# Unread identity products in eight waits of TensorE, in a four-layer graph network kernel

## The chip, the cores and the metric

The kernel runs on the 8 NeuronCores of one Trainium2 chip. The batch of 128 graphs is cut into 8 shards of 16, and no core talks to another. The metric is the device time of the slowest core, in microseconds, as the median of several runs. The kernel before takes 377.94 us (three runs, 377.45 to 378.15).

## The reference

The input x is 128 graphs x 128 nodes x 256 features in float32, with one 128 x 128 adjacency mask for all. Four layers follow each other, each of the form `x = x + layer(relu(layernorm(x)), adj)`:

```
layer 0: o = relu(h W1 + b1); graph attention without mask (512 wide), elu, + o;
         o = relu(. W2 + b2); graph attention with mask (256 wide), elu, + o, relu
layer 1: four-head graph attention with mask: softmax(leaky_relu(f1_i + f2_j)) (x W), elu
layer 2: four-head dot-product attention with q, k, v, masked softmax, output projection
layer 3: softmax(leaky_relu((x W1)(x W2)^T), mask) (x W3), relu
```

A graph attention computes h = x W, two dot products of each row of h with a vector, the matrix of their sums through a leaky relu, a softmax over a row, and the product of that matrix with h.

## The kernel before, in words

A core handles its 16 graphs as 8 units of 2 (u = 0 to 7), with 256 rows (T) a unit. Every unit passes layer 0 (jobs named `xt`, `m1`, `h1`, `s1`, `p1`, `v1`, `m2`, `h2`, `s2`, `p2`, `v2`, `y0`), layer 1 (jobs `1x` to `1v`), layer 2 (`2x` to `2y`) and layer 3 (`3x` to `3y`). Up to three units are in layer 0 at once and others in later layers, so the units overlap like a pipeline; at its start and its end few units are under way.

All orders are written out by hand. Each engine's program is one list of calls: `xt(0); m1(0, 0); ...` in the TensorE block, and such lists for ACT, DVE and POOL. Nothing is moved at run time. An engine waits on semaphores, each of which another engine counts up.

The 8 PSUM banks are shared by a written plan, `BANK_JOBS`: one text a bank, and in it the jobs that use the bank, one after the other, as name:unit:part. `claim(name, u, k)` in the TensorE block waits until the job before it in its bank has been taken by its readers, and returns the bank. After the claim a job waits for its inputs and then issues its matmuls, the first of them with `start=True`, so that it overwrites what the bank held.

Products in high precision are made of three: a float32 operand is split into a high and a low part, and L393, L394 and L395 (function `three`) are its three pairings: high x high, high x low and low x high. So ACT writes the high part of a tile (for instance L698 `a_in_hi`, L775 `b_in_hi_lo`, L837 `c_in_hi`) and DVE then the low part (L1000 `a_in_lo`, L1090, L1166 `c_in_lo`). A projection waits for both. Transposes are products with the identity (L404), and the attention's probabilities pass from ACT (exp) by DVE (reciprocal) and POOL (L1264, L1274, L1303: times the inverse sum) to such a transpose, then by ACT (L736, L811, L860) back to SBUF.

The end of the program belongs to units 5 to 7: `x_c(5)` (job 3x:5:0), `h_c(5)` (3h:5:0), the transposes `bx(7, 2)` of `bt_last`, `g_c(5)`, the query and key projections of unit 7, its scores, `bp(7, 2, 0)` (job 2p:7:0) and `bp(7, 2, 1)`, `p_c(5)`, `v_l2(7)` (L603), `y_c(5)` (L652), `y_l2(7)`, and then the layer 3 jobs of units 6 and 7. ACT's L832 is the high part of `v_l2`'s result, one a unit, ACT's L759 the relu of `m2`, and L736 the copy of the transposed probabilities of `p1` or `p2`.

At the start `warm` already issues 12 + 8 products of the identity into bank 7 (L448) while the first x and weight are still on their way.

Of the kernel before, what the change touches and what calls it, by code (L numbers as in the profile page):

```python
# [39 lines left out]
)  # L40


def gnn_stack_kernel(nc, ins, out):
# [7 lines left out]
    P = 128  # L51
# [14 lines left out]
    with ctx:  # L66
        def sb(name, shape, dt=f32):
            return ctx.enter_context(nc.sbuf_tensor(name, shape, dt))
# [31 lines left out]
        ident = sb("ident", [P, P])  # L100
# [160 lines left out]
        bank_of, before = {}, {}  # L261
        for i, jobs in enumerate(BANK_JOBS):
            previous = None
            for text in jobs.split():
                name, u, k = text.split(":")
# [4 lines left out]
        def at(u, n, k):  # L270

            return u * n + k + 1
# [4 lines left out]
        def taken(name, u, k=0):  # L277
            return J[name].taken, at(u, J[name].n, k)
# [14 lines left out]
        def staged(*parts):  # L293
# [6 lines left out]
                  ("w_h3", h3_w, staged(c3[0]))]  # L300
        w_plan = [(name, w, st, sem(name + "_loaded")) for name, w, st in w_plan]
        SPLIT = {name: i + 1 for i, (name, _, _, _) in enumerate(w_plan)}

        right_small = sb("a_right", [P, FC * 2 * HEADS])
# [10 lines left out]
        with nc.Block() as block:  # L315
# [57 lines left out]

            @block.tensor
            def _(pe):
                def claim(name, u, k=0):

                    job = before[name, u, k]
                    if job:
                        pe.wait_ge(*taken(*job))  # L380
                    return bank_of[name, u, k]

                def need_split(u, name):
# [49 lines left out]
                def fold(u, j):  # L433
                    left, st, right, right_st, w, kc, dc, n, loaded = f_plan[j]
                    psum = claim("fold", 0, j)
                    pe.wait_ge(loaded, 16 * (1 + len(st)))
                    for k in range(kc):
                        for d in range(dc):
                            last = nc.tensor.matmul(psum[:, k * n:(k + 1) * n], stage_rows(st, d, dc)[:, k * P:(k + 1) * P],
                                                    cols(right_st, dc)[:, d, :], start=d == 0, stop=d == dc - 1)  # L440
                    last.then_inc(J["fold"].full, 1)
# [9 lines left out]
                def xt(u):  # L451
                    psum = claim("xt", u)
                    if u == 0:
                        pe.wait_ge(ident_ready, 2)
                    pe.wait_ge(S["axn_ready"], at(u, 1, 0))
                    transposes(psum, [axn(u)[:, g, c * P:(c + 1) * P] for c in range(FC) for g in range(G)]).then_inc(J["xt"].full, 1)

                def m1(u, j):
                    psum = claim("m1", u, j)
                    pe.wait_ge(*taken("xt", u))  # L460
                    need_split(u, "w_mlp1")
                    project(psum, mlp1_w, pair(a_in, u), FC, (2 * j, 2 * j + 1)).then_inc(J["m1"].full, 1)
# [895 lines left out]
```

## Time and profile before

| | |
|---|---|
| median of the runs | 377.94 us (377.45 to 378.15, 3 runs) |
| profiled execution | 377.17 us |
| its span on the slowest core (5) | 375.4 us |
| spans of the eight cores | 374.1 to 375.4 us |
| TensorE busy | 337.2 us, 90% |
| DVE busy | 290.2 us, 77% |
| ACT busy | 267.7 us, 71% |
| POOL busy | 115.2 us, 31% |
| chain that ended last | PE 42%, DVE 26%, ACT 23%, issue 4%, POOL 4% |

The profiled execution's own time is a little longer than its span, since a launch has work around it. Shares of busy time are means over a long steady middle, a start in which the weights arrive, and an end in which one unit after the other runs out. The page cuts the span into 40 slices of about 9.4 us; a line of tenths for each engine shows how busy it was, and the line PEclk how much of TensorE's full clock was granted.

### The profile page before, as it was taken

What the parts mean: (1) busy time and instruction counts of PE and PEld (TensorE: products, weight loads), DVE (VectorE), ACT (ScalarE), POOL (GpSimd) and SP (SyncE); (2) the same over time, 40 slices, a digit from 0 to 9 for tenths busy, and PEclk for the clock granted to TensorE, in tenths of its full rate; (3) what the DMA queues carried; (4) which work ended last, traced back from release to release, by engine and by line L of the source; (5) the groups of instructions that cost most, each with busy time, mean ns of one, the idle gap of its engine ahead of it and who ended that gap; (6) DMA issues with size and microseconds to landing.
All of it is one profiled execution on the core that took longest, in us unless ns stands there. A gap on an engine that the chain in (4) does not pass through costs nothing.

```text
span 375.4 us, 7284 instructions; the slowest of 8 cores (374.1 to 375.4 us)
## 1 busy us (share of the span) xinstructions
PE 337.2 (90%) x2536; PEld 304.4 (81%) x2536; DVE 290.2 (77%) x775; ACT 267.7 (71%) x772; POOL 115.2 (31%) x154
## 2 busy tenths in 40 slices
PE   7698997799979989999999899999899889967874
PEld 7686986788868978898899889888898878856663
DVE  4688998998899599899797996788997858462342
ACT  2647766779759969966978789559959859615333
POOL 2002202061151353525113324144351653340231
PEclk9899899999999999999999999999999999989699
DMA  7885100000000000000000000000000000000001
GB/s 185 219 222 168 31 28 0 3 0 2 1 3 3 0 2 2 1 3 0 2 0 3 3 28 2 0 2 29 3 2 17 13 3 29 2 28 2 14 15 56
DMA packets 10787, 10.50 MB, mean 28 GB/s; under 512 B 2176, under 2 KB 9728, under 8 KB 10752
## 3 DMA queue, kind: packets, MB, share of 16 engines
q1 hardware_dynamic: 10752, 10.04, 9.7%
q8 instruction: 21, 0.34, 0.4%
q14 instruction: 14, 0.11, 0.1%
HBM read 7.94 MB, written 2.10 MB: 27 GB/s over the span
## 4 chain that ended last, share of the span: by engine, by line
PE 42%; DVE 26%; ACT 23%; issue 4%; POOL 4%; POOLq 0%; DVEq 0%; ACTq 0%
PE bank L393 9%; PE bank L394 8%; PE bank L395 8%; ACT bz_even L802 4%; PE bank L404 4%; ACT bz_odd L802 3%; DVE a_in_hi_float L1022 3%; PE bank L568 2%; PE bank L448 2%; DVE a_in_lo_float L1022 2%; POOL b_rs L1251 2%; PE bank L488 2%; DVE b_st L973 1%; ACT o L706 1%; DVE a_mid_lo L1006 1%
## 5 line engine op out<-in xcount | busy, mean ns | idle before, releaser
L1264 POOL TENSOR_TENSOR az<-az,a_inv 128x256 f32<-128x256 f32 x16 | 10.3, 641 | 70.7 <-DVE a_inv L1038 70.6
L1274 POOL TENSOR_TENSOR bz_even<-bz_even,b_inv 128x512 f32<-128x512 f32 x16 | 17.5, 1091 | 31.6 <-DVE b_inv L1124 21.6
L393 PE MATMUL bank<-fc_w_hi,a_mid_hi 128*128 128x512 f32 x64 | 25.6, 401 | 0.0
L394 PE MATMUL bank<-fc_w_lo,a_mid_hi 128*128 128x512 f32 x64 | 25.0, 390 | 0.0
L395 PE MATMUL bank<-fc_w_hi,a_mid_lo 128*128 128x512 f32 x64 | 25.0, 390 | 0.0
L393 PE MATMUL bank<-a_in_hi,mlp_w_hi 128*128 128x256 f32 x64 | 19.7, 308 | 3.9 <-DVE a_in_lo L1000 3.9
L1274 POOL TENSOR_TENSOR bz_odd<-bz_odd,b_inv 128x512 f32<-128x512 f32 x12 | 13.4, 1124 | 24.4 <-DVE b_inv L1120 21.2
L393 PE MATMUL bank<-a_mid_hi,mlp_w_hi 128*128 128x256 f32 x64 | 18.9, 295 | 1.4 <-DVE a_mid_lo L1058 1.4
L715 ACT ACTIVATE ah<-bank 128x512 f32<-128x512 f32 x16 | 9.7, 605 | 13.3 <-PE bank L395 13.2
L394 PE MATMUL bank<-a_in_lo,mlp_w_hi 128*128 128x256 f32 x64 | 18.7, 292 | 0.0
L395 PE MATMUL bank<-a_in_hi,mlp_w_lo 128*128 128x256 f32 x64 | 18.6, 291 | 0.0
L394 PE MATMUL bank<-a_mid_lo,mlp_w_hi 128*128 128x256 f32 x64 | 18.1, 282 | 0.0
L395 PE MATMUL bank<-a_mid_hi,mlp_w_lo 128*128 128x256 f32 x64 | 18.1, 282 | 0.0
L488 PE MATMUL bank<-apt,ah 128*128 128x128 f32 x128 | 17.5, 289 | 0.2 <-issue 0.2
L706 ACT ACTIVATE o<-bank,mlp_b 128x256 f32<-128x256 f32 x32 | 13.5, 484 | 5.1 <-PE bank L395 4.9
L488 PEld LDWEIGHTS bank<-apt,ah 128*128 128x128 f32 x128 | 16.4, 202 | 0.8 <-issue 0.6
L393 PEld LDWEIGHTS bank<-a_in_hi,mlp_w_hi 128*128 128x128 f32 x64 | 12.9, 201 | 4.6 <-DVE a_in_lo L1000 4.4
L1045 DVE SCALAR_TENSOR_TENSOR o<-bank,o 128x512 f32<-128x512 f32 x24 | 16.3, 681 | 0.0
L1006 DVE TENSOR_TENSOR a_mid_lo<-o,a_mid_hi 128x512 fp32r<-128x512 f32 x16 | 13.2, 836 | 4.0 <-ACT a_mid_hi L711 3.9
L1022 DVE SCALAR_TENSOR_TENSOR a_in_lo_float<-ah,fc_a 128x512 f32<-128x512 f32 x16 | 11.8, 736 | 5.5 <-ACT ah L715 5.3
L1249 POOL TENSOR_TENSOR b_ve<-b_mv,eps_t 128x2 f32<-128x2 f32 x16 | 4.2, 266 | 37.9 <-DVE b_mv L977 37.9
L730 ACT ACTIVATE az<-az,a_max 128x128 f32<-128x128 f32 x32 | 12.7, 402 | 3.8 <-DVE a_max L1034 3.8
(426 smaller groups left out, 1393.7 us busy)
## 6 DMA issues: line engine op xcount, KB each, us to landing
x<-in_x SPq DMA_DIRECT2D x8, 256.0 KB, 4.2
out<-x SPq DMA_DIRECT2D x8, 256.0 KB, 2.3
bz_even<-in_w_mlp SPq DMA_DIRECT2D x1, 512.0 KB, 5.2
bpt_even<-in_w_fc SPq DMA_DIRECT2D x1, 512.0 KB, 7.0
bpt_odd<-in_w_fc SPq DMA_DIRECT2D x1, 512.0 KB, 9.5
fc_a<-in_a_fc SPq DMA_DIRECT2D x1, 512.0 KB, 10.9
bt_odd<-in_w_mlp SPq DMA_DIRECT2D x1, 512.0 KB, 11.2
c<-in_w_hand SPq DMA_DIRECT2D x1, 256.0 KB, 11.2
```

The lines of the kernel that those rows point to most:

```text
L393: nc.tensor.matmul(psum, lhs[0], rhs[0], start=start, stop=False)
L394: nc.tensor.matmul(psum, lhs[0], rhs[1], start=False, stop=False)
L395: return nc.tensor.matmul(psum, lhs[1], rhs[0], start=False, stop=stop)
L404: last = nc.tensor.transpose(psum[:, i * P:(i + 1) * P], s, ident[:, :])
L488: last = nc.tensor.matmul(psum[:, i * T + g * N:i * T + (g + 1) * N], ah[u % A_UNITS][:, g, c * P:(c + 1) * P], apt[u % A_UNITS][:, g * N: ...
L706: last = nc.scalar.activation(o1[u % A_UNITS][:, m, :], bank("m1", u, j)[:, i * T:(i + 1) * T], ACT.Relu, bias=mlp1_b[:, m:m + 1])
L730: last = nc.scalar.activation(z, z, ACT.Exp, bias=a_max[u % A_UNITS][:, g:g + 1], accum_out=a_sum[u % A_UNITS][:, g:g + 1])
L802: last = nc.scalar.activation(bz[bs(u)][:, g, h * N:(h + 1) * N], src[:, h * N:(h + 1) * N], ACT.Exp, bias=b_max[bs(u)][:, g, h:h + 1], sc ...
L1006: nc.vector.tensor_tensor(a_mid[1][u % A_UNITS][:, r, :], o1[u % A_UNITS][:, r, :], a_mid[0][u % A_UNITS][:, r, :], ALU.subtract).then_inc ...
L1022: last = nc.vector.scalar_tensor_tensor(out=aE(u, k)[:, 0:a.shape[2]], in0=h, scalar=1.0, in1=a[:, k, :], op0=ALU.mult, op1=ALU.mult, accu ...
L1045: nc.vector.scalar_tensor_tensor(out=aR(u, k % 2), in0=bank(name, u, j)[:, :], scalar=0.0, in1=aR(u, k % 2), op0=ALU.max, op1=ALU.add).the ...
L1274: nc.gpsimd.tensor_tensor(z, z, spread(b_inv[bs(u)][:, g, :]), ALU.mult).then_inc(S[f"b{l}_norm"], 1)
```

## The change

A table `IDLE_PRODUCTS` names eight jobs, each with a number. `claim` looks the job up: after the wait for the bank, and ahead of the job's waits for its inputs, it issues that many 128 x 128 x 128 products of the identity with itself into the first 128 columns of the claimed bank. Nothing reads them, and the job's own first matmul overwrites them. In all 51 products are added (4, 9, 6, 6, 7, 11, 6 and 2). No wait, no order and no other instruction is changed.

```diff
+IDLE_PRODUCTS = (
+    "m1:0:0:4 m1:1:0:9 p1:0:0:6 3x:5:0:6 3h:5:0:7 2p:7:0:11 3h:6:0:6 3p:6:0:2"
+)
             def _(pe):
+                idle_products = {}
+                for text in IDLE_PRODUCTS.split():
+                    name, u, k, n = text.split(":")
+                    idle_products[name, int(u), int(k)] = int(n)
+
                 def claim(name, u, k=0):
 
                     job = before[name, u, k]
                     if job:
                         pe.wait_ge(*taken(*job))
+                    for _ in range(idle_products.get((name, u, k), 0)):
+                        nc.tensor.matmul(bank_of[name, u, k][:, 0:P], ident[:, :], ident[:, :], start=True, stop=True)
                     return bank_of[name, u, k]
```

## Rows read from the trace of the kernel before

**Rows 1.** The page: the span, and the granted clock in 40 slices.

```profile
span 375.4 us, 7284 instructions; the slowest of 8 cores (374.1 to 375.4 us)
...
PEclk9899899999999999999999999999999999989699
```

**Rows 2.** Busy time by stretch, core 5: stretch, length, engines (instructions), clock, DMA, GB/s.

```profile
16.41:19.50 3.09, 3.09 (x14) 3.09 (x15) 2.06 (x2) 2.18 (x4) 0.00 (x0) 0.50 0.79 166
...
37.00:40.00 3.00, 3.00 (x13) 2.82 (x13) 2.35 (x7) 1.75 (x4) 0.00 (x0) 0.50 0.34 87
...
333.60:336.90 3.30, 3.24 (x16) 2.98 (x15) 1.40 (x3) 1.20 (x2) 1.86 (x2) 0.50 0.00 0
...
347.30:354.00 6.70, 5.78 (x29) 4.26 (x30) 1.27 (x5) 3.28 (x10) 1.91 (x3) 0.50 0.00 0
```

**Rows 3.** The same view of core 6, its early part.

```profile
12.00:40.00 28.00, 23.24 (x138) 20.02 (x137) 22.93 (x57) 20.42 (x44) 2.20 (x3) 1.00 0.70 189
```

**Rows 4.** Timeline of TensorE, core 5, 2.3:5.6 and 6.3:8.45: start, us, instructions, idle before.

```profile
1.85 4.00 PE L448 MATMUL bank<-ident 128*128 128x128 f32 x17 [1.85 <-POOL pow_t L1243]
...
6.09 2.40 PE L448 MATMUL bank<-ident 128*128 128x128 f32 x20
```

**Rows 5.** Timeline of TensorE, core 5: jobs behind six of the waits.

```profile
16.41 0.58 PE L393 MATMUL bank<-a_in_hi,mlp_w_hi 128*128 128x256 f32 x1 [2.48 <-DVE a_in_lo L1000]
...
34.98 0.41 PE L404 MATMUL bank<-ident,az 128*128 128x128 f32 x2 [1.81 <-POOL az L1264]
...
329.97 0.63 PE L404 MATMUL bank<-ident,c 128*128 128x128 f32 x4 [1.78 <-DVE c L982]
...
332.61 0.36 PE L393 MATMUL bank<-h_w_hi,c_in_hi 128*128 128x256 f32 x1 [2.01 <-DVE c_in_lo L1166]
...
347.71 1.09 PE L404 MATMUL bank<-ident,bz_last 128*128 128x128 f32 x4 [2.90 <-POOL bz_last L1274]
...
368.90 0.41 PE L404 MATMUL bank<-ident,c 128*128 128x128 f32 x2 [0.80 <-POOL c L1303]
```

**Rows 6.** Timeline of ACT, core 5.

```profile
8.96 0.60 ACT L698 ACTIVATE a_in_hi<-bank 128x512 fp32r<-128x512 f32 x1 [1.47 <-PE bank L404]
...
35.42 0.39 ACT L736 ACTIVATE apt<-bank 128x256 f32<-128x256 f32 x1 [0.41 <-PE bank L404]
...
47.74 0.84 ACT L759 ACTIVATE o<-bank,mlp_b 128x256 f32<-128x256 f32 x2 [0.93 <-PE bank L395]
...
324.09 0.59 ACT L832 ACTIVATE b_in_hi_lo_even<-bank 128x512 fp32r<-128x512 f32 x1
```

**Rows 7.** Timeline of ACT, core 6, the same instructions.

```profile
8.65 0.60 ACT L698 ACTIVATE a_in_hi<-bank 128x512 fp32r<-128x512 f32 x1 [2.20 <-PE bank L404]
...
34.38 0.39 ACT L736 ACTIVATE apt<-bank 128x256 f32<-128x256 f32 x1 [0.42 <-PE bank L404]
...
45.32 0.84 ACT L759 ACTIVATE o<-bank,mlp_b 128x256 f32<-128x256 f32 x2 [1.22 <-PE bank L395]
...
321.65 0.59 ACT L832 ACTIVATE b_in_hi_lo_even<-bank 128x512 fp32r<-128x512 f32 x1
```

**Rows 8.** Timeline of ACT, core 3, its first L698.

```profile
9.66 0.60 ACT L698 ACTIVATE a_in_hi<-bank 128x512 fp32r<-128x512 f32 x1 [3.05 <-PE bank L404]
```

**Rows 9.** Timeline of DVE, core 5, late.

```profile
332.97 1.68 DVE L982 TENSOR_SCALAR bt_last<-x,b_mv,b_rs 128x256 f32<-128x256 f32 x2 [0.51 <-POOL b_rs L1251]
```

**Rows 10.** Timeline of TensorE, core 5, late.

```profile
322.67 1.09 PE L603 MATMUL bank<-bpt_even,b_even 128*64 128x128 f32 x16
...
337.68 0.28 PE L393 MATMUL bank<-b_in_hi_lo_last,q_w_hi 128*128 128x256 f32 x1
...
349.11 1.09 PE L404 MATMUL bank<-ident,bz_last 128*128 128x128 f32 x4 [0.32 <-POOL bz_last L1274]
...
350.98 1.98 PE L603 MATMUL bank<-bpt_last,b_last 128*64 128x128 f32 x16 [0.20 <-ACT bpt_last L811]
```

## The prediction

> **What bounds the kernel now.** The first lines of the page come first [rows 1]: a span of 375.4 us on the slowest core, 374.1 to 375.4 over the eight. The PEclk line stands at 9 nearly everywhere and falls to 8 or 6 only in slices 2, 5, 36 and 38, near the start and in the last eighth, which is where the eight places lie. The busy times by stretch then show where: on core 5 TensorE was granted 0.50 in 16.4 to 19.5, 37 to 40, 333.6 to 336.9 and 347.3 to 354 [rows 2], that is 1.2 GHz instead of 2.4. Each fall comes after TensorE had stood idle: before 16.41 for 2.48 us, before 34.98 for 1.81, before 329.97 and 332.61 for 1.78 and 2.01, before 347.71 for 2.90 [rows 5]. The idle time is not to be had, since TensorE waits there for DVE, ACT or POOL. What can be had is the speed of the matmuls behind it, where TensorE sets the end.
>
> The second reading is core against core, since the cores run the same program and differ in the falls. Core 6 keeps 1.00 from 12 to 40 us [rows 3]. So the price of the two early falls can be measured instead of argued.
>
> **What is added.** 51 products of the identity, each of which the trace shows as two records. The warm-up products at the kernel's start are the same instruction, and they show both levels [rows 4]: 17 records in 4.00 us, less some 0.4 for the length of the last, which is 0.21 a record and 0.43 a product at the low one, and 20 in 2.40, less the 0.28 of the last, which is 0.11 a record and 0.22 a product at the high one. That the spacing halves while nothing but these products runs says that they raise the clock, and so that they should be able to hold it.
>
> **Does a product delay the work behind it?** A place costs nothing while its products end before the awaited semaphore. At the high level: 9 products, 2.0 us against 2.48 of idle; 6, 1.3 against 1.81; 6, 1.3 against 1.78; 7, 1.6 against 2.01; 11, 2.5 against 2.90; 2, 0.4 against 0.80 [rows 5]. The other two places (4 products at m1:0:0 and 6 at 3h:6:0) repeat the pattern. Each begins under the tail of the last real matmul, so about 0.5 us of true idle stays in front of each job. The bank they write was claimed, and the job's first matmul starts its sum afresh: no new wait. They read the identity, which nobody writes. I take 0. The other end: if all ran at the low level, 0.43 each, they would take 21.9 us, of which about 6 would stand beyond the waits (for the nine, 3.9 against 2.5; for the eleven, 4.7 against 2.9, and so on).
>
> **What is removed, place by place.**
> First low stretch: ACT's first L736 runs at 35.42 on core 5 and 34.38 on core 6; of these 1.04 us core 5 was 0.31 behind at its first L698 already (8.96 against 8.65) [rows 6, 7]. 0.73 us remain for the fall. Its 14 matmuls took 3.09 us [rows 2], and at twice the clock half of that, 1.5 us, goes; so 0.73 is what the waits for the weights behind it let through. Bounds 0 to 1.5.
> Second: from that L736 to the first L759, 12.32 us on core 5, 10.94 on core 6, so 1.38 us. Bounds 0 (DVE is nearly full there) to 1.5, half of 3.00 us [rows 2].
> Are these kept to the end? From the first L759 to the seventh L832 core 5 takes 276.35 us and core 6 276.33 [rows 6, 7]. The lead is passed on whole through the middle, by every engine alike.
> Third: work up to 334.65 is hidden, since the transposes at 334.8 need the bt_last that DVE writes until 332.97 + 1.68 [rows 9]. From there to the query projection at 337.68 [rows 10] TensorE does 4 transposes and 12 matmuls in 2.9 us, mostly low. At the high level they would take 1.9; and the chain by ACT and DVE to the lower half, which that projection needs, gains only on its transposes. I take 0.9. Bounds 0.4 to 1.5.
> Fourth: the second group of 4 transposes takes 1.09 us low [rows 10] against 0.63 high (at 329.97 [rows 5]), 0.46 us; then v_l2(7), 1.98 us low (350.98) against 1.09 high for the same 16 records (322.67) [rows 10], 0.89. ACT, DVE and the output projection follow in one chain. 1.35 us. Bounds 0 to 1.8.
> Sum on core 5: 0.73 + 1.38 + 0.9 + 1.35 = 4.4 us, span 371.0.
>
> **Slowest of eight.** A core is slow afterwards by when its first x arrives. Core 3's first L698 is at 9.66 [rows 8], 0.70 behind core 5's. Such a core has no more luck with the clock to make it up, so I add 0.7: span 371.7, 3.7 less. The profiled execution took 377.17 for its 375.4, 1.77 around it, so the profiled execution becomes 373.5. The median of the runs shown is 377.94, 0.77 above the profiled one. With that, 374.3.
>
> **Rivals.**
> A. The last fall moves and stays. After the 11 products TensorE still stands idle for 0.6 us before 347.71, then between the two groups of transposes for about 0.9 (they begin at 347.71 and 349.11, and at the high level take 0.63 [rows 5, 10]), and again twice before 350.98 [rows 10]: some 2.2 us in pieces. On core 5 the clock fell after one gap of 1.81, and core 6 kept it behind the same gap, so it can go either way. If it falls at 350, v_l2(7) and what follows run low: 0.9 to 1.35 us on that core, time 375.2 to 375.7. For it: one of eight cores is enough, if it is the slowest. Against it: it need not be the slowest. It decides at the moment at which the fall comes, before or after 351.
> By the Trainium skill (TensorE: Matmul & The Clock Gate, Part 4: PE-mode transpose), transposes don't count for the clock as other matmuls do, and between 347.7 and 350.4 TensorE does nothing but transposes; by that rule this fall is the likely one and the time is rival A's. No row here tells transposes from other matmuls in this.
> B. The early lead is not taken over: behind a filled wait some DVE or DMA wait, hidden now, ends last. Then only 0.9 + 1.35 remain, less 0.7 or not: 375.7 to 376.4. Against it stands core 6.
> C. The products don't hold the clock, too short or too thin: nothing gained, and nothing lost if they still run high: 377.9. Against it stands the warm-up.
> D. Slower: a place is reached with the clock already low. It decides where an earlier gap lets the clock fall before the products begin. Then each costs 0.43, and the eleven before bp(7,2,0) alone delay the transposes by 4.7 - 2.9 = 1.8 us, the nine by 1.4, all places 6 at most: without the gain 379.3 to 384. Against it: on core 5 the clock was at the high level when each of the long waits began, but for the two around 330 to 333, which are filled themselves.
>
> **Chances.** Forecast 0.50, A 0.32, B 0.07, C 0.07, D 0.04. This kernel's measurement tells about 0.2% from no change, 0.76 us. Faster than 377.18: the forecast, A and B, 0.89; within: C, 0.07; slower: D, 0.04. The range: 4.4 us without the penalty for a late x, and half a microsecond more for cores that pay both early falls and a late x now, gives 373.0; A with the low ends of the third and second stretch gives 376.2. That leaves C, D and a little of each side out.
>
> **What would show it.** PEclk at 9 in slices 2, 5, 36 and 38; in the stretches of [rows 2], 1.00 on every core, perhaps but for one after 350. Idle in front of the eight jobs 0.5 to 0.7 us each, none zero. First L736 to first L759 near 10.9 us on all cores, to the seventh L832 unchanged at 276.3. Spans of the cores ordered by their first L698. Products spaced 0.11 a record everywhere; a spacing of 0.21 in any place is D. Wrong would be: a fall in the same stretches in spite of the products (C), L759 later than 10.9 behind L736 with the clock high (B), or 350 to 354 still at 0.50 (A).

## The result: 374.7 us, 0.8% less, and what the profile after shows

The changed kernel takes 374.69 us in the median of 9 runs (373.94 to 378.56), the kernel before 378.16 in 9 runs beside it. The ratio is 0.992 (95% interval 0.989 to 0.995); it weighs all runs and isn't the quotient of the two medians, which is 0.991. The profiled execution took 374.29 us. Now and then a run of any of these kernels falls into a slower state, with all cores of one die at a lower clock (one of the nine of the kernel before, 396.13 us), and such runs are left out of all medians, ratios and spans here.

The page of the kernel after, its first line and the granted clock in 40 slices:

```profile
span 372.3 us, 7482 instructions; the slowest of 8 cores (370.4 to 372.4 us)
...
PEclk9999999999999999999999999999999999999899
```

Three of the four dips of [rows 1] are gone; the one in slice 38 is shallower and not gone. The view of the cores says on whom it falls: span and mean granted clock of each core of the kernel after.

```profile
core 0: 371.6 us, clock 1.000
core 1: 372.4 us, clock 0.995
...
core 3: 371.7 us, clock 0.999
core 4: 371.9 us, clock 1.000
core 5: 372.3 us, clock 0.995
...
core 7: 370.4 us, clock 0.999
```

(Core 2 took 370.7 us and core 6 371.6.) Cores 1 and 5 are the two slowest, and they are the two with the low clock. Now TensorE's timeline on core 1 of the kernel after (start, length, instruction, idle before and its releaser). The products are L392, and the kernel's other lines stand 12 further down than before.

```profile
16.91 0.39 PE L405 MATMUL bank<-a_in_hi,mlp_w_hi 128*128 128x256 f32 x1 [0.47 <-DVE a_in_lo L1012]
...
34.68 0.44 PE L416 MATMUL bank<-ident,az 128*128 128x128 f32 x2 [0.37 <-POOL az L1276]
...
328.12 0.66 PE L416 MATMUL bank<-ident,c 128*128 128x128 f32 x4 [0.34 <-DVE c L994]
328.61 1.73 PE L392 MATMUL bank<-ident 128*128 128x128 f32 x14
330.76 0.38 PE L405 MATMUL bank<-h_w_hi,c_in_hi 128*128 128x256 f32 x1 [0.42 <-DVE c_in_lo L1178]
...
333.05 0.63 PE L416 MATMUL bank<-ident,bt_last 128*128 128x128 f32 x4 [0.61 <-DVE bt_last L994]
...
342.21 2.62 PE L392 MATMUL bank<-ident 128*128 128x128 f32 x22
345.17 0.66 PE L416 MATMUL bank<-ident,bz_last 128*128 128x128 f32 x4 [0.34 <-POOL bz_last L1286]
346.65 0.63 PE L416 MATMUL bank<-ident,bz_last 128*128 128x128 f32 x4 [0.82 <-POOL bz_last L1286]
347.65 0.41 PE L416 MATMUL bank<-ident,c 128*128 128x128 f32 x2 [0.37 <-POOL c L1315]
348.06 1.79 PE L615 MATMUL bank<-bpt_last,b_last 128*64 128x128 f32 x16
349.78 2.07 PE L664 MATMUL bank<-c 128*128 128x256 f32 x4
```

Where [rows 5] had 2.48, 1.81, 1.78, 2.01 and 2.90 us of idle time, there are 0.47, 0.37, 0.34, 0.42 and 0.34 now. Each of these batches of products ends before the awaited signal, so none of them delays its job. 14 records in 1.73 us and 22 in 2.62, less 0.28 for the length of the last, are 0.11 a record: the high level. The last two lines are the fall that is left. The same two on core 0, in the same view:

```profile
347.78 0.41 PE L416 MATMUL bank<-ident,c 128*128 128x128 f32 x2 [0.38 <-POOL c L1315]
348.19 1.09 PE L615 MATMUL bank<-bpt_last,b_last 128*64 128x128 f32 x16
349.21 1.13 PE L664 MATMUL bank<-c 128*128 128x256 f32 x4
```

16 records in 1.09 against 1.79, four in 1.13 against 2.07. The busy time by stretch gives the clock of core 1 there (columns as in [rows 2]):

```profile
348.10:351.80 3.70, 3.70 (x21) 2.96 (x22) 0.69 (x1) 0.98 (x2) 0.00 (x0) 0.54 0.00 0
```

So the 3.0 us between core 5 before (375.4) and core 1 after (372.4) can be added up. First the marks, on ACT's timeline of core 1 after, which answer [rows 6] (line numbers are 12 up: the L832 of [rows 6] is L844 here, and this kernel's L832 is the query's copy):

```profile
9.48 0.60 ACT L710 ACTIVATE a_in_hi<-bank 128x512 fp32r<-128x512 f32 x1 [2.38 <-PE bank L416]
...
35.16 0.39 ACT L748 ACTIVATE apt<-bank 128x256 f32<-128x256 f32 x1 [0.36 <-PE bank L416]
...
46.14 0.84 ACT L771 ACTIVATE o<-bank,mlp_b 128x256 f32<-128x256 f32 x2 [1.22 <-PE bank L407]
...
322.32 0.59 ACT L844 ACTIVATE b_in_hi_lo_even<-bank 128x512 fp32r<-128x512 f32 x1
...
336.88 0.84 ACT L832 ACTIVATE bt_last<-bank,q_b 128x256 f32<-128x256 f32 x2 [1.19 <-PE bank L407]
...
349.89 0.60 ACT L844 ACTIVATE b_in_hi_lo_last<-bank 128x512 fp32r<-128x512 f32 x1 [1.40 <-PE bank L615]
```

The last two of these marks on core 5 of the kernel before, which [rows 6] doesn't show (its L820 is the query's copy):

```profile
339.31 0.84 ACT L820 ACTIVATE bt_last<-bank,q_b 128x256 f32<-128x256 f32 x2 [0.83 <-PE bank L395]
...
352.99 0.60 ACT L832 ACTIVATE b_in_hi_lo_last<-bank 128x512 fp32r<-128x512 f32 x1 [1.79 <-PE bank L603]
```

| from mark to mark, us | before, core 5 | after, core 1 | after, core 0 |
|---|---|---|---|
| start to first high part of x | 8.96 | 9.48 | 9.70 |
| to first copy of `apt` | 26.46 | 25.68 | 25.68 |
| to first relu of `m2` | 12.32 | 10.98 | 10.98 |
| to seventh high part of `v_l2` | 276.35 | 276.18 | 276.08 |
| to the query's copy, unit 7 | 15.22 | 14.56 | 14.56 |
| to `v_l2(7)`'s high part | 13.68 | 13.01 | 12.32 |
| to DVE's last sum | 18.89 | 19.22 | 18.85 |
| to the end | 3.52 | 3.29 | 3.43 |
| span | 375.4 | 372.4 | 371.6 |

By line, from the first column to the second: +0.52, -0.78, -1.34, -0.17, -0.66, -0.67, +0.33, -0.23. The fall that is left costs core 1 against core 0 0.69 + 0.37 = 1.06 us.

### The profile page after: what moved, and what is told of

The parts are those of the page before. It is cut to its first block, busy times and chain, and to the rows that moved or that the text cites. A ratio compares the mean times of both kernels' runs of the same rounds, so it can differ in the third digit from the quotient of the medians.

```text
span 372.3 us, 7482 instructions; the slowest of 8 cores (370.4 to 372.4 us)
## 1 busy us (share of the span) xinstructions
PE 344.4 (93%) x2638; PEld 312.2 (84%) x2638; DVE 289.7 (78%) x775; ACT 266.9 (72%) x772; POOL 115.3 (31%) x154
## 4 chain that ended last, share of the span: by engine, by line
PE 40%; DVE 26%; ACT 24%; issue 5%; POOL 4%; POOLq 0%; DVEq 0%; ACTq 0%
PE bank L405 8%; PE bank L407 7%; PE bank L406 7%; ACT bz_even L814 4%; PE bank L416 4%; ACT bz_odd L814 3%; DVE a_in_hi_float L1034 3%; PE bank L580 2%; PE bank L460 2%; POOL b_rs L1263 2%; DVE a_in_lo_float L1034 2%; ACT o L718 1%; PE bank L615 1%; PE bank L664 1%; DVE b_st L985 1%
## 5 line engine op out<-in xcount | busy, mean ns | idle before, releaser
L405 PE MATMUL bank<-fc_w_hi,a_mid_hi 128*128 128x512 f32 x64 | 25.7, 402 | 0.4 <-DVE fc_w_lo L930 0.4
L500 PE MATMUL bank<-apt,ah 128*128 128x128 f32 x128 | 16.3, 277 | 0.2 <-issue 0.2
L1057 DVE SCALAR_TENSOR_TENSOR o<-bank,o 128x512 f32<-128x512 f32 x24 | 16.3, 681 | 0.0
L500 PEld LDWEIGHTS bank<-apt,ah 128*128 128x128 f32 x128 | 15.4, 191 | 0.8 <-issue 0.6
L1034 DVE SCALAR_TENSOR_TENSOR a_in_hi_float<-ah,fc_a 128x512 f32<-128x512 f32 x16 | 14.5, 908 | 0.0
```

The lines of the kernel that those rows point to most:

```text
L405: nc.tensor.matmul(psum, lhs[0], rhs[0], start=start, stop=False)
L500: last = nc.tensor.matmul(psum[:, i * T + g * N:i * T + (g + 1) * N], ah[u % A_UNITS][:, g, c * P:(c + 1) * P], apt[u % A_UNITS][:, g * N: ...
L1034: last = nc.vector.scalar_tensor_tensor(out=aE(u, k)[:, 0:a.shape[2]], in0=h, scalar=1.0, in1=a[:, k, :], op0=ALU.mult, op1=ALU.mult, accu ...
L1057: nc.vector.scalar_tensor_tensor(out=aR(u, k % 2), in0=bank(name, u, j)[:, :], scalar=0.0, in1=aR(u, k % 2), op0=ALU.max, op1=ALU.add).the ...
```

## The experiments

Twelve kernels ran, in three sets, each on one chip with the kernel before beside it: early3 to plus_two, change_again to over16, own_sem to lean6. The kernel before took 378.2 us in the first and second set (slowest core 376.4, middle core 375.3 to 375.4) and 378.8 in the third (377.0, 375.4). "Slowest core" and "middle core" are medians over the runs: of the largest span, and of all spans. The middle core shows what a change does to the schedule, the slowest what is paid. For the change itself, in its nine runs, they are 372.8 and 371.9.

**early3**, the first three places alone.

```diff
-    "m1:0:0:4 m1:1:0:9 p1:0:0:6 3x:5:0:6 3h:5:0:7 2p:7:0:11 3h:6:0:6 3p:6:0:2"
+    "m1:0:0:4 m1:1:0:9 p1:0:0:6"
```

> Only the first three places keep their products (m1:0:0, m1:1:0, p1:0:0). Theory (the products hold TensorE's clock, and each stretch counts by itself): the low stretches at 16 to 40 us are gone, those at 330 to 354 stay as before. On a core that had both early ones 0.8 + 1.35 us go, so the time is about 2.1 us under the kernel before, 0.994 of it; L736 to L759 takes 10.95 us on all cores and the late pieces stay at 7.5 or 8.5 us (c_in_lo to the query copy) and 5.06 (second norm to v_l2's high part). Rival (the early lead is lost again in the middle where DVE is full): under 0.5 us, 0.999.

376.76 us, ratio 0.997 (0.996 to 0.999), middle core 373.8: 1.5 us where 2.1 were forecast. The early lead is there in full. On core 5 the first relu of `m2` comes at 45.23, 2.51 before [rows 6]'s, of which 0.41 is an earlier x. But the late part is another than before. Core 3 of this kernel, TensorE's timeline:

```profile
330.20 0.55 PE L405 MATMUL bank<-h_w_hi,c_in_hi 128*128 128x256 f32 x1 [2.01 <-DVE c_in_lo L1178]
...
332.90 1.05 PE L416 MATMUL bank<-ident,bt_last 128*128 128x128 f32 x4
```

and its busy time by stretch:

```profile
329.30:336.10 6.80, 5.90 (x28) 5.93 (x29) 3.12 (x7) 1.20 (x2) 3.66 (x5) 0.51 0.00 0
```

The low stretch covers the whole of `h_c(5)`, the transposes and `g_c(5)`, 6.8 us where core 5 before had 3.3 [rows 2]. From the seventh high part to the query's copy cores 3, 4 and 5 of this kernel take 16.3 us against 15.22. The kernel before had a core like that too: core 6, which keeps the clock early [rows 3]. Its busy time by stretch:

```profile
329.30:336.10 6.80, 5.92 (x28) 5.95 (x29) 3.10 (x6) 1.20 (x2) 3.64 (x5) 0.51 0.00 0
```

It too takes 16.3 us (321.65 to 337.94). The prediction read core 6 only up to 321.65 and so missed that. Cores 0, 1 and 7 fall once more at 357 to 361, with clocks of 0.57 to 0.63 in that stretch. Cores 3, 4 and 5 are those of early3 that come first to the seventh high part (321.4 to 321.7), and like core 6 before they pay for it. But the time of arrival alone doesn't decide it: core 1 of early3 comes at 321.74 and takes 15.2, and in the kernel before core 0 comes at 323.08 and takes 16.2, core 2 at 323.00 and takes 15.3. What is shown is that a core with the early lead meets the same late waits with another pattern of low stretches, and that part of the lead is given back there.

**late5**, the other five alone.

```diff
-    "m1:0:0:4 m1:1:0:9 p1:0:0:6 3x:5:0:6 3h:5:0:7 2p:7:0:11 3h:6:0:6 3p:6:0:2"
+    "3x:5:0:6 3h:5:0:7 2p:7:0:11 3h:6:0:6 3p:6:0:2"
```

> Only the last five places keep their products. Theory: early stretches as before (L736 to L759 12.3 us on most cores), late ones gone but for one on some cores; 0.67 + 1.34 us go, less 1.07 where the clock falls in v_l2(7): 1 to 2 us, 0.995 to 0.997. Together with the kernel of the early three it makes the whole gain of the change, about 3.1 us. Rival (late stretches were hidden by ACT and POOL): under 0.5 us.

375.60 us, 0.994 (0.992 to 0.995), middle core 373.05, 2.25 us less. The first early fall is there on all eight cores and the second on cores 1, 2 and 6 (12.3 us from `apt` to `m2`; 10.9 on the others). In 328 to 338 the clock is 1.00, at 349 cores 5 and 7 fall. The two halves add up: 0.3% and 0.6% against the change's 0.8%.

**one_each**, every place kept, one product in each.

```diff
-    "m1:0:0:4 m1:1:0:9 p1:0:0:6 3x:5:0:6 3h:5:0:7 2p:7:0:11 3h:6:0:6 3p:6:0:2"
+    "m1:0:0:1 m1:1:0:1 p1:0:0:1 3x:5:0:1 3h:5:0:1 2p:7:0:1 3h:6:0:1 3p:6:0:1"
```

> One product in each of the eight places instead of 4, 9, 6, 6, 7, 11, 6, 2. Theory (it is the clock, so enough of the wait must be filled): the low stretches are where they were and the time is that of the kernel before, 0.999 to 1.001. Rival (a product just before the job helps by itself, by its weights or its instructions being at hand, whatever the clock does): most of the 3 us gain is there with eight products. Second rival (any matmul in the gap is enough to hold the clock): the low stretches vanish with one product each.

377.79 us, 0.999 (0.998 to 1.000), middle core 375.0: nothing that can be told from no change. So it is the filling of the waits that brings the gain and not an instruction there. One place is an exception. TensorE on core 0 of this kernel:

```profile
31.80 0.38 PE L392 MATMUL bank<-ident 128*128 128x128 f32 x2
33.68 0.44 PE L416 MATMUL bank<-ident,az 128*128 128x128 f32 x2 [1.50 <-POOL az L1276]
...
34.70 1.96 PE L500 MATMUL bank<-apt,ah 128*128 128x128 f32 x16
```

1.50 us of idle instead of 1.81, and on all eight cores `apt` to `m2` is 11.0 us: the second early fall is gone with one product. On core 0 the first fall is missing too, and its seventh high part comes at 321.57. From there to the query's copy it takes 16.1 us: the long stretch again, and 1 us of the lead is gone. Cores 2, 3 and 5 take 16.1 there as well. So the 1.3 us of the second fall are gained, but most of it is given back in the late part: the middle core ends 0.3 under the kernel before's 375.3.

**plus_two**, the change and two more places, the second `bp(7, 2)` (gap 0.82) and 3p:5:0.

```diff
-    "m1:0:0:4 m1:1:0:9 p1:0:0:6 3x:5:0:6 3h:5:0:7 2p:7:0:11 3h:6:0:6 3p:6:0:2"
+    "m1:0:0:4 m1:1:0:9 p1:0:0:6 3x:5:0:6 3h:5:0:7 2p:7:0:11 3h:6:0:6 3p:6:0:2 2p:7:1:3 3p:5:0:1"
```

> The change with two more places: 3 products ahead of bp(7,2,1) (2p:7:1), where TensorE waited 0.82 us, and 1 ahead of p_c(5) (3p:5:0), where it waited 0.37. Theory (the last fall, at 348 us on two of eight cores, comes from the pieces of idle time that the change leaves around 345 to 348): no core falls there, second norm to v_l2's high part takes 3.72 us on all cores, and the slowest core gains up to 1.07 us on the change: 0.989 of the kernel before. Rival (the fall comes because TensorE does nothing but products with the identity and transposes there, which count for little): the fall stays on about a quarter of the cores and the time is that of the change, 0.992. Slower than the change if a product overruns: by 0.2 at each place at most.

No fall on any of the eight cores in the profile, and the middle core is at 371.2, the best so far. Yet the time is 375.98, 0.993 (0.991 to 0.995), as single cores are late: 7 of 48 spans stand over 1.5 us above the middle (4 of the 7 have a mean clock of 0.994 or 0.995 as well). The profiled execution has one, core 7 with 374.2 at clock 1.000. DVE's timeline there:

```profile
29.08 0.17 DVE L976 TENSOR_SCALAR q_b<-q_b 128x2 f32<-128x2 f32 x1 [3.83 <-DMA o_b<-in_b_o]
```

The first instruction of `input_consts` waits 3.83 us for a bias, `o_b`, that it doesn't read: six small loads share one semaphore. Nothing of the products is near it.

**change_again**, the change once more beside the next three.

> The change itself once more, on the chip that the next three share, to compare with: 0.992 of the kernel before, a middle core at 371.9, the slowest at 372.8 or, where one core waits for constants, 374 to 376.

374.49 us, 0.991 (0.988 to 0.994), slowest core 372.7, middle core 371.9: as the first time. In the profile cores 1, 2 and 3 fall, at 347.7. Over both sets 2 to 5 of the eight cores have a mean clock under 0.997 in 14 of the 16 runs, and one in the other two. They end 1.1 us after the rest in the mean, 0.75 in the median, and in 13 of the 16 runs the slowest core is one of them. In four of the 13 that core is at 374.9 to 376.7, 3 us and more above the middle, so the fall of about 1 us isn't the whole of its delay.

**consts_later**, plus_two with the wait on `o_b` moved behind DVE's first `inverse`.

```diff
-                input_consts(0); dots(0, 0, 1); diag(0, 0); dots(1, 0, 0); less_max(0, 0); a_stats(2); weight_lo(0, 4); inverse(0, 0)
+                dots(0, 0, 1); diag(0, 0); dots(1, 0, 0); less_max(0, 0); a_stats(2); weight_lo(0, 4); inverse(0, 0); input_consts(0)
```

> The change with the two more places, and on DVE input_consts(0) moved from ahead of dots(0,0,1) to behind inverse(0,0), some 7 us later. Theory (the cores that end 2 to 4 us behind the others wait on DVE for the landing of the last small constant, o_b, and everything of unit 0 stands behind that wait): no core is more than 1 us above the middle one, the slowest core at about 371.8 to 372.3 and the time 373.7 to 374.2, 0.988 of the kernel before; the 1.5 us of DVE work that now stand in a fuller stretch cost 0 to 0.6. Rival (the stragglers have another cause, as the landing of x or of the weights): as many of them as with the two more places, 375 to 376.

374.88 us, 0.991 (0.988 to 0.995). Only 2 of 56 spans are far above the middle, against 7 of 48, which is too few to settle the matter, and the middle itself goes up by 1.05 to 372.25: behind `inverse` DVE is full, and `apt` to `m2` becomes 12.2 us.

**before_consts**, the same move in the kernel before.

> The kernel before with that move of input_consts(0) alone, no products. Theory: 0.997 to 1.001, since a late constant is mostly hidden there, h1(0,1) coming 0.8 us later with the clock low. Rival (the move is a gain of its own of 1 us or more): 0.997 or less, and then what the moved kernel gains over the change isn't the stragglers' alone.

379.29 us, 1.004 (1.001 to 1.007), middle core 1.1 later. The move costs the same in the kernel before, which the expectation missed.

**over16**, 16 products ahead of the first `bp(7, 2)` instead of 11, more than the wait holds.

```diff
-    "m1:0:0:4 m1:1:0:9 p1:0:0:6 3x:5:0:6 3h:5:0:7 2p:7:0:11 3h:6:0:6 3p:6:0:2"
+    "m1:0:0:4 m1:1:0:9 p1:0:0:6 3x:5:0:6 3h:5:0:7 2p:7:0:16 3h:6:0:6 3p:6:0:2"
```

> The change with 16 products instead of 11 ahead of bp(7,2,0): 5 more, 0.22 us each, 1.1 us against the 0.35 us of idle that the eleven leave. Theory (a product beyond the wait delays the job one for one): the transposes start 0.75 us later against the end of the scores, and the middle core and the time grow by 0.5 to 0.75 us, to 0.994; the gap of 0.82 before the second group shrinks, which may keep the clock up on a core where it fell. Rival (the products pass behind the wait for nothing, since the job's own matmuls overtake them or the chain by ACT and POOL is later anyway): the time of the change.

373.77 us, 0.991 (0.988 to 0.994); slowest core 371.9, 0.8 less than change_again's, middle core 371.2, 0.7 less. It was expected to cost 0.5 to 0.75 us, and by the spans it gained as much; by the ratio it can't be told from change_again's 0.991, as 5 of its 88 spans are late (373.7 to 376.1). TensorE on core 1 of over16:

```profile
341.74 3.74 PE L392 MATMUL bank<-ident 128*128 128x128 f32 x32
345.32 0.60 PE L416 MATMUL bank<-ident,bz_last 128*128 128x128 f32 x4
346.20 0.63 PE L416 MATMUL bank<-ident,bz_last 128*128 128x128 f32 x4 [0.28 <-POOL bz_last L1286]
347.20 0.41 PE L416 MATMUL bank<-ident,c 128*128 128x128 f32 x2 [0.38 <-POOL c L1315]
347.60 1.09 PE L615 MATMUL bank<-bpt_last,b_last 128*64 128x128 f32 x16
```

ACT on the same core, which copies the transposes:

```profile
345.69 0.39 ACT L867 ACTIVATE c<-c,c_max_even 128x128 f32<-128x128 f32 x1
...
346.08 0.57 ACT L823 ACTIVATE bpt_last<-bank 128x512 f32<-128x512 f32 x1
```

and TensorE and ACT on core 1 of change_again:

```profile
341.86 2.62 PE L392 MATMUL bank<-ident 128*128 128x128 f32 x22
344.82 0.66 PE L416 MATMUL bank<-ident,bz_last 128*128 128x128 f32 x4 [0.34 <-POOL bz_last L1286]
346.31 0.63 PE L416 MATMUL bank<-ident,bz_last 128*128 128x128 f32 x4 [0.82 <-POOL bz_last L1286]
...
347.71 1.98 PE L615 MATMUL bank<-bpt_last,b_last 128*64 128x128 f32 x16
```

```profile
346.18 0.57 ACT L823 ACTIVATE bpt_last<-bank 128x512 f32<-128x512 f32 x1
```

Counted from the start of its products, the transposes come 3.58 us later instead of 2.96, so the products do overrun by 0.6. But the copy comes 4.34 later against 4.32: ACT is in the exp of unit 5 (L867) until then, in both. The overrun lies in a slack behind the wait. In return the gap between the two groups shrinks from 0.82 to 0.28, and `v_l2(7)` runs at the high level, on this core and on all eight of the profiled execution. In 7 of the 11 runs no core has a mean clock under 0.997. In the other four one or two have, and these five spans are exactly the late ones: the fall is gone from the cores that come in time. The stretch with the transposes, core 1 of over16:

```profile
345.20:347.70 2.50, 1.84 (x15) 1.22 (x15) 0.22 (x2) 2.01 (x7) 1.47 (x2) 1.00 0.00 0
```

**own_sem**, over16 with the two late biases on a semaphore of their own, so that `input_consts` waits for four loads.

```diff
-        rows_loaded = sem("rows_loaded")
+        rows_loaded, bias_loaded = sem("rows_loaded"), sem("bias_loaded")
...
-                        sp.dma_start(dst[:, :], ins[src].rearrange("(a f) -> a f", a=1).to_broadcast([P, F])).then_inc(consts_loaded, 16)
+                        sp.dma_start(dst[:, :], ins[src].rearrange("(a f) -> a f", a=1).to_broadcast([P, F])).then_inc(bias_loaded, 16)
...
-                    dve.wait_ge(consts_loaded, 16 * 6)
+                    dve.wait_ge(consts_loaded, 16 * 4)
```

(ACT's wait goes to four as well; the two readers of the biases, on DVE and POOL, wait on the new one.)

> The kernel with 16 products ahead of bp(7,2,0), and the two broadcast vectors v_b and o_b count on a semaphore of their own, which only their readers await (POOL's out_bias(0), DVE's v_bias(0)); the masks on DVE then wait for the four small loads ahead of them alone. Theory (some stragglers are cores on which DVE stands for the landing of o_b): no row of the trace shows DVE waiting for o_b before 40 us, fewer cores lie over 1.5 us above the middle one than the 5 of 88 without it, 2 or less of 88, the middle core stays at 371.2 and the time at 373.4 to 373.8. Rival (stragglers come from x or the weight loads): as many as before.

373.83 us, 0.988 (0.984 to 0.992), the best ratio of the study, beside a kernel before at 378.8. Slowest core 371.95, middle core 371.5, one late span in 48, and no wait of DVE on `o_b`. Against over16's 371.9 and 371.2 the cores don't say more than "as good". Nor is the theory on the late cores shown: 1 in 48 can't be told from over16's 5 in 88, and over16's profile has no wait on `o_b` either.

**before_own**, the same semaphore in the kernel before.

> The kernel before with that semaphore alone. Both theories: 0.998 to 1.000, middle core 375.3, since with the low clock h1(0,1) comes later and the vector is nearly always there. If it is 0.997 or less, the landing of o_b was a cost of the kernel before already and the comparison with the products has to be read against this.

378.35 us, 0.9995 (0.997 to 1.002), middle core 375.35; 5 of 96 spans are still far above it. The separate semaphore does nothing that can be measured there, and late cores have other causes too.

**over_p1**, the same overrun at an early place: 11 products ahead of the first `p1` instead of 6.

```diff
-    "m1:0:0:4 m1:1:0:9 p1:0:0:6 3x:5:0:6 3h:5:0:7 2p:7:0:11 3h:6:0:6 3p:6:0:2"
+    "m1:0:0:4 m1:1:0:9 p1:0:0:11 3x:5:0:6 3h:5:0:7 2p:7:0:11 3h:6:0:6 3p:6:0:2"
```

> The change with 11 products instead of 6 ahead of p(0,0) (p1:0:0): 5 more are 1.12 us against 0.37 of idle left. Theory (a product beyond the wait delays the job one for one; with 16 ahead of bp(7,2,0) the delay was hidden only because ACT came to that job later anyway): here ACT waits for these transposes, so L736 comes 0.75 us later behind the same start, and the middle core and the time grow by 0.7 us, to 0.994. Rival (the overrun is absorbed here too, by DVE's full stretch behind it): under 0.2 us.

376.12 us, 0.9925 (0.990 to 0.996), slowest core 374.25, but middle core 371.9, the change's. TensorE on core 1 of over_p1:

```profile
32.03 2.62 PE L392 MATMUL bank<-ident 128*128 128x128 f32 x22
34.48 0.38 PE L416 MATMUL bank<-ident,az 128*128 128x128 f32 x2
```

No idle is left, and from the start of POOL's product with the inverse sum (33.25) to ACT's copy (34.90) it is 1.65 us, in change_again 33.72 to 34.86, 1.14: 0.5 late. At the relu of `m2` it is 0.18 (12.31 against 12.13 from the same start on core 0). ACT's next copy, of x, came behind 0.37 us of idle in the change and follows at once here, so most of the overrun is absorbed. Why the slowest core is 1.5 us later than the change's was not traced; one source, of another kind, is in the last section. So this run shows what the overrun costs on the cores in the middle, and not that it is free.

**lean6**, over16 without the places m1:0:0 and 3p:6:0 and with one product at p1.

```diff
-    "m1:0:0:4 m1:1:0:9 p1:0:0:6 3x:5:0:6 3h:5:0:7 2p:7:0:11 3h:6:0:6 3p:6:0:2"
+    "m1:1:0:9 p1:0:0:1 3x:5:0:6 3h:5:0:7 2p:7:0:16 3h:6:0:6"
```

> Six places: m1:1:0 9, p1:0:0 with a single product, 3x:5:0 6, 3h:5:0 7, 2p:7:0 16, 3h:6:0 6; m1:0:0 and 3p:6:0 have none. Theory (the clock falls only where enough idle time comes together; a single product at p1:0:0 was enough when each place had one): no low stretch between 12 and 365 us on any core, and the time of the kernel with 16 at that place, 0.991, middle core 371.2. Rival (with one each the second fall was absent only because the first had shifted the work, and p1:0:0 needs its six): L736 to L759 takes 12.3 us on some cores instead of 10.95, and these cores are 1.35 us longer.

375.32 us, 0.991 (0.988 to 0.994), slowest core 372.55, middle core 371.5. The middle core is own_sem's, which has all eight places, so nothing is seen to be missed of the two left out. But one product at `p1` isn't enough on every core: on core 6 `apt` to `m2` is 12.31 us, with this row in its busy time by stretch:

```profile
36.00:38.00 2.00, 2.00 (x11) 1.91 (x10) 1.91 (x5) 0.89 (x3) 0.00 (x0) 0.50 0.44 98
```

The idle time before `p1` is 1.60 us there; on the other seven cores, which keep the clock, it is 1.19 to 1.50, as on all eight of one_each (1.49 or 1.50).

## Why the prediction was right, and where it was not

The time was forecast at 374.3 and is 374.7, inside the range, though not every step held.

- **What bounds it**: the low clock behind the long waits. Shown by early3, late5 and one_each together: where the products fill the waits the falls are gone and the time with them, and the same places with one product each bring nothing that can be measured.
- **The added products cost nothing**: right. Idle time of 0.34 to 0.47 is left before the jobs of [rows 5] shown above (0.18 and 0.25 at the last two places), less than the 0.5 to 0.7 forecast and nowhere zero. All run at the high level, so rival D has no place. Too many cost nothing at the late place (over16) and 0.18 us at the relu of `m2` (over_p1).
- **First term**: 0.73 forecast, 0.78 measured. **Second**: 1.38 and 1.34. **Kept through the middle**: 276.35 became 276.18. All as read from core against core. Rival B, as it was put (a hidden wait of DVE or a DMA), did not come; but the lead alone would have lost 0.6 of its 2.1 us, as early3 shows, to the long low stretch near 330 and to falls at 357 to 361, which the change's late products take away. The prediction followed core 6 to 321.65 and took the lead as kept from there on.
- **Third term mis-sized**: 0.9 forecast, 0.66 measured. The query waits for a chain (transposes, ACT, DVE) whose transposes come 3.0 us behind the start of `c_in_lo` in both kernels, as DVE writes `bt_last` until then. Only what TensorE does behind that got faster, and the working gave it too much.
- **Fourth term**: 1.35 forecast. Core 0 has it in full (13.68 to 12.32 is 1.36), cores 1 and 5 only half (0.67) and 0.37 less behind it. This is the step that failed: the forecast counted the last fall as gone on every core, and rival A, the fall that moves and stays, came true on two of eight in the profile, and in the runs on one to five each time. As the prediction said, one core is enough if it is the slowest, and a core with a low clock is the slowest in 13 of 16 runs.
- **Slowest of eight**: the 0.7 for a late x. Core 4 had the latest x, 9.95, and ended at 371.9; the forecast was 371.7. So that term was near right, for a core that keeps the clock. But the slowest core was not chosen by its x: the spans stand in the order of x only among the cores without a fall, apart from core 3, whose DVE waited 1.78 us for `o_b`.

Why was the time near all the same? A was priced at 375.2 to 375.7, and its fall costs 0.8 us in the slowest core's median (372.7 against over16's 371.9) instead of 0.9 to 1.35 on top of a late x. The falling core need not be the one with the late x, so the two penalties don't add up in full. And part of it is luck. The slowest span of the profile was forecast at 371.7 and is 372.4, 0.7 more. What the profiled execution has around its span is 1.89 instead of 1.77, but the median of the runs lies only 0.40 above the profiled execution (374.69 against 374.29), where 0.77 was carried over from the kernel before. So 0.7 + 0.1 - 0.4 leaves the 0.4 us by which the forecast was low. Without that offset the time would have been 375.1, close to A's 375.2. The time lies between the forecast and A, with A's mechanism.

In over16 the same ten transposes follow as in the change, between 345.3 and 347.6, and the clock stays at 1.00 on all eight cores. So transposes in a row don't bring the fall by themselves. By the Trainium skill (TensorE: Matmul & The Clock Gate, Part 4: PE-mode transpose) transposes don't count as other matmuls do and the full clock doesn't engage for them, which spoke for A. These rows speak against it in its strict form. What differs is the idle time ahead of and between them (0.34 and 0.82 against none and 0.28). Whether transposes weigh less than other matmuls was not measured. They are not the instruction that was added: a transpose shows as one record (four in x4), an added product as two (11 in x22).

What stays open: why core 0 keeps the clock and core 1 loses it behind the same gaps (0.83 and 0.38 against 0.82 and 0.37 us). And the late cores, 2 to 15% of the spans, in the kernel before too: one was traced to the `o_b` load, the others were not, and why a late core so often has a fall as well is open too.

## What to carry to other kernels

Where cores run the same program, compare a core that loses the clock at a wait with one that doesn't: the difference at the next fixed mark is the price of the fall, and here it held to 0.05 us for the two early ones. Follow both cores to the end, since the one with the lead can lose it later. If TensorE waits anyway, unread products into the bank that it has already claimed cost nothing up to the awaited signal, nor a little beyond it where the reader behind the job is busy; fill the wait to the end rather than nearly. Fill all the falls in a chain, or the one left over takes back part of the lead, and judge by the slowest core and the middle core, since only the first is paid and only the second shows the schedule.

## What the runs showed of the hardware that was not expected

- **A third level of the clock.** In the third set some of cores 4 to 7 had it, in before_own, over_p1 and lean6, but not in own_sem. Busy time by stretch of over_p1, core 1 and then core 5:

```profile
48.00:56.00 8.00, 8.00 (x50) 7.13 (x49) 7.46 (x20) 4.18 (x8) 0.00 (x0) 1.00 0.12 35
...
48.00:56.00 8.00, 8.00 (x40) 6.93 (x39) 7.14 (x18) 4.40 (x9) 0.00 (x0) 0.85 0.10 35
```

  Full in both, and a clock of 0.85 on core 5, 0.81 in 50 to 54. It costs: from the relu of `m2` to the first `y0` core 5 takes 26.5 us and core 0 25.7. Products can't help, as TensorE doesn't idle there. By the Trainium skill (TensorE: Matmul & The Clock Gate, Part 1, Seeing it yourself) a current limit sets a whole die to 13/16 of the clock, 81.2%; the value agrees, and only cores of one die show it, though in over_p1 two of its four don't. It comes with no one kernel, and it adds to the slow cores of over_p1 and lean6.
- **The same wait can bring low stretches of different length.** In early3 nothing near 330 was edited, and its low stretch doubled from 3.3 to 6.8 us on three of eight cores, as on cores 0 and 6 before. What decides between the two stays open; arrival at the seventh high part doesn't order them.
- **A load that nobody needs yet can hold an engine.** 3.83 us on DVE, for 128 x 256 values of a bias, as six loads count up one semaphore. It was seen at that size on one core of one profile; core 3 after had 1.78 us of it.
